# Half of one attention's value projection moved into its pairs, and an exponential reordered in the other

**Profiler page.** The page is one execution under the profiler, slowest core; times in us unless marked ns, Lnnn a source line. Parts: engine busy times, 40 slices in busy tenths (PEclk is TensorE's granted clock), DMA queues, the critical chain, the costliest instruction groups (busy, mean ns, idle before and its releaser), DMA issues.

```text
span 2498.6 us, 44760 instructions; the slowest of 8 cores (2464.0 to 2498.6 us)
## 1 busy us (share of the span) xinstructions
PE 2244.8 (90%) x13492; PEld 994.4 (40%) x13492; DVE 1406.5 (56%) x2644; ACT 1160.6 (46%) x1416; POOL 646.3 (26%) x789
## 2 busy tenths in 40 slices
PE   5889999999788999889998989997889999999996
PEld 2323333333234444444544443332444444445432
DVE  4667777776365562333336976775565623333377
ACT  2289999999912114444440113667121144445300
POOL 2100000000021114444435531000211144444463
PEclk9989999999999999999999999997999999999999
DMA  7253333322274446676659653100744466766586
GB/s 165 68 79 58 52 54 58 52 45 50 43 219 136 84 113 200 195 223 177 193 149 232 206 168 52 27 10 1 223 132 84 115 198 207 231 201 182 173 261 214
DMA packets 120898, 332.91 MB, mean 133 GB/s; under 512 B 31200, under 2 KB 31456, under 8 KB 115808
## 3 DMA queue, kind: packets, MB, share of 16 engines
q0 software_dynamic: 71568, 202.51, 35.2%
q1 hardware_dynamic: 49104, 127.54, 14.5%
HBM read 505.07 MB, written 109.05 MB: 246 GB/s over the span
## 4 chain that ended last, share of the span: by engine, by line
PE 60%; DVE 13%; DMA 11%; issue 7%; ACT 7%; POOL 1%; DVEq 1%; another core or an unknown queue 0%; SPq 0%; ACTq 0%; POOLq 0%
PE PP L823 16%; PE PP L862 10%; PE PP L580 8%; DVE xt L493 6%; PE PP L615 6%; PE PP L636 5%; ACT E L678 5%; PE PP L898 5%; DMA SL<-wbf,wrow_i 5%; PE PP L451 3%; PE PP L852 2%; DMA xt<-x 2%; DVE xt L481 2%; PE PP L660 2%; DVE stats L500 2%
## 5 line engine op out<-in xcount | busy, mean ns | idle before, releaser
L678 ACT ACTIVATE E<-PP,bias 128x1024 bf16<-128x1024 f32 (+1 forms) x608 | 633.0, 1111 | 106.9 <-PE PP L615 89.3
L823 PE MATMUL PP<-XT,SGU 128*128 128x512 bf16 x2048 | 477.5, 383 | 4.1 <-DVE HH L1154 3.8
L862 PE MATMUL PP<-SL,XGT 128*128 128x512 bf16 x1280 | 308.2, 384 | 39.2 <-DMA SL<-wbf,wrow_i 29.9
L823 PEld LDWEIGHTS PP<-XT,SGU 128*128 128x128 bf16 x2048 | 200.7, 99 | 248.0 <-issue 14.8
L1162 DVE TENSOR_TENSOR hb<-sil,PP 128x256 bf16<-128x256 bf16 x160 | 67.4, 421 | 380.3 <-ACT sil L923 366.5
L615 PE MATMUL PP<-Q,K 64*128 64x512 bf16 (+2 forms) x1376 | 241.7, 367 | 33.2 <-ACT E L678 29.5
L636 PE MATMUL PP<-E,ones 128*64 128x512 bf16 (+1 forms) x1216 | 228.8, 399 | 34.7 <-ACT num L687 23.1
L580 PE MATMUL PP<-XT,wqk 128*128 128x512 bf16 x960 | 254.8, 383 | 0.2
L1212 POOL DMA_INDIRECT SL<-wbf,wrow_i x160 | 160.8, 1005 | 336.9 <-PE PP L898 307.6
L421 PE MATMUL PP<-SDW,HH 128*128 128x512 bf16 x1024 | 234.3, 387 | 12.3 <-DVE xt L481 3.9
L532 ACT COPY XT<-PP 128x1024 bf16<-128x1024 bf16 x64 | 64.8, 1012 | 339.6 <-PE PP L431 339.6
(11 more groups left out here) (170 smaller groups left out, 2709.0 us busy)
## 6 DMA issues: line engine op xcount, KB each, us to landing
yd<-Y SPq DMA_DIRECT2D x160, 256.0 KB
wbf<-wexp POOLq DMA_DIRECT2D x48, 512.0 KB, 6.2
x<-xt SPq DMA_DIRECT2D x48, 512.0 KB
xt<-x SPq DMA_DIRECT2D x48, 512.0 KB
xt<-xin SPq DMA_DIRECT2D x32, 512.0 KB
SGU<-sgu POOLq DMA_DIRECT2D x32, 512.0 KB
xnd<-xn SPq DMA_DIRECT2D x32, 256.0 KB, 2.7
SDW<-sd POOLq DMA_DIRECT2D x32, 256.0 KB, 6.3
```

Of the source, the lines that this page charges most:

```text
L678: e.activation(E[n % 6][:].rearrange("p (h q) -> p h q", h=2)[:, :, lo:QC], PP[n % 2][:].rearrange("p (h q) -> p h q", h=2)[:, :, lo:QC], ...
L823: mm = e.matmul(P[b + m // 8], SGU[hc % 2][:, m * 128:m * 128 + 128], XT[:, cc * S + qc * QC:cc * S + qc * QC + QC], start=(cc == 0), stop ...
L862: mm = e.matmul(P[4 + i % 2], XGT[i % 2][:, cc * 128:cc * 128 + 128], SL[i % 4][:, cc * 512:cc * 512 + 512], start=(cc == 0), stop=(cc == 7))
```

**Starting point.**

| | before |
|---|---|
| median of 3 runs, us | 2522.72 |
| the profiled execution's own time, us | 2500.11 |
| its span on the slowest core, us (all cores: 2464.0 to 2498.6) | 2498.6 |
| TensorE (PE) busy, us | 2244.8 (90%) |
| VectorE (DVE) busy, us | 1406.5 (56%) |
| ScalarE (ACT) busy, us | 1160.6 (46%) |
| GpSimd (POOL) busy, us | 646.3 (26%) |
| chain that ended last, by engine | PE 60%, DVE 13%, DMA 11%, issue 7%, ACT 7% |

**Task.**

```python
def attn_a(x):                     # 16 heads of 64
    q, k = rope(x @ w_q.T), rope(x @ w_k.T)
    v = x @ w_v.T
    coefs = softmax(q @ k.T / sqrt(64), axis=-1)
    coefs = where(causal, coefs, 0.0)
    return (coefs @ v) @ w_o.T
def attn_b(x):                     # 16 heads of 64
    mask = where((j <= i) & (j >= i - 256), 0.0, -1e9)
    return (softmax(q @ k.T / 8 + mask, axis=-1) @ v) @ Wo.T
...
x = x + attn_a(layernorm(x))
x = x + ffn(layernorm(x))          # shared expert, and 4 of 16 routed experts
x = x + attn_b(layernorm(x))
x = x + ffn(layernorm(x))
```

**Modification.** In stage 0 only the first 512 columns of `V` are made, in banks 6 and 7 by turns, and ScalarE copies both; only that half of the weights is loaded first. The other 512 columns (heads of pairs 4 to 7) are made tile by tile in the last 15 steps of pairs 0 to 3 of the first attention, four matmuls at a time, and copied by VectorE; the output weights are loaded into `WVO` from pair 4. In the second attention ScalarE's two copies out of a group stand ahead of the exponential of the same step, with the inverse behind it. In stage 2 the first half of a tile's value product waits for ScalarE's copy alone and the second for VectorE's.

```diff
--- before.py
+++ after.py
@@ -145,6 +145,8 @@
         p, k = n // per, n % per
         if n < total:
             yield "scores", n
+        if a and n < total:
+            yield "exp", n
         if 1 <= n <= total:
             yield "mask", n - 1
         for m in ((n - 3, n - 2) if a and n % 2 else () if a else (n - 2,)):
@@ -157,6 +159,10 @@
                 g = 4 * steps[m][0] + steps[m][1]
                 yield "copyout", g
                 pending += ([("recip", (g, i)) for i in range(4)] if a else []) + [("finish", g)]
+        if not a and n < total:
+            yield "exp", n
+        if not a and n >= 2 and steps[n - 2][4]:
+            yield "inverse", 4 * steps[n - 2][0] + steps[n - 2][1]
         if p + ahead < CC and n < total:
             if a and k < 48 and k % 2 == 0:
                 u, r = k // 6, k % 6
@@ -168,6 +174,9 @@
                     yield "rope", (p + 1, u, r // 2)
         if a and p + 1 < CC and n < total and k >= 54 and k % 2 == 0 and k < 62:
             yield "chain", (p + 1, (k - 54) // 2)
+        if a and p < 4 and k >= 49 and k % 2:
+            j = (k - 49) // 4
+            yield "vhalf", (4 * p + j, 6 if j in (0, 3) else 7, 4 * ((k - 49) // 2 % 2))
         if not a and n < total:
             if p + ahead < CC:
                 for m in range(64 * k // 12, 64 * (k + 1) // 12):
@@ -302,7 +311,7 @@
         return {n: nc.alloc_semaphore(n) for n in names}
 
     ts = sems("const", "fill", "wvo", "rwl", "xl0", "xl1", "xl2", "xs0", "xs1", "xs2", "ad", "cm", "st", "mvs", "eps",
-              "rs", "xns", "xd0", "xd1", "tr", "te", "vp", "va", "vd", "lg", "pr", "g0", "g1", "g2", "g3", "g4", *[f"g{i}" for i in range(5, 16)], "cast")
+              "rs", "xns", "xd0", "xd1", "tr", "te", "vp", "va", "vd", "vq", "ve", "wvh", "lg", "pr", "g0", "g1", "g2", "g3", "g4", *[f"g{i}" for i in range(5, 16)], "cast")
     ATT = ("w0", "w1", "cs", "u", "ra", "ue", "rb", "qk", "sqs", "cn", "cr", "ct", "cx", "cbm", "bia",
            "nd", "bp", "bsq", "sc", "ex", "mk", "pv", "ev", "rc", "ao")
     FFN = ("gs0", "gs1", "sdl", "gate", "up", "si", "mu", "sig", "self", "msk", "pfx", "hot", "mark", "tok",
@@ -443,12 +452,15 @@
                     vt = 16 * (ph // 2) + tt
                     if tt == 0:
                         e.wait_ge(ts["wvo"], 128 + 256 * (ph // 2))
-                    else:
-                        e.wait_ge(ts["va"], vt)
-                        e.wait_ge(ts["vd"], vt)
-                    for half in range(2):
+                    if ph == 0 and tt >= 2:
+                        e.wait_ge(ts["va"], tt - 1)
+                    for half in range(2 if ph else 1):
+                        if ph and tt and half == 0:
+                            e.wait_ge(ts["va"], vt)
+                        if ph and tt and half == 1:
+                            e.wait_ge(ts["vd"], tt)
                         for cc in range(CC):
-                            mm = e.matmul(P[6 + half], XT[:, cc * S + tt * 128:cc * S + tt * 128 + 128],
+                            mm = e.matmul(P[6 + (half if ph else tt % 2)], XT[:, cc * S + tt * 128:cc * S + tt * 128 + 128],
                                           WVO[:, cc * H + half * QC:cc * H + half * QC + QC],
                                           start=(cc == 0), stop=(cc == CC - 1))
                         mm.then_inc(ts["vp"], 1)
@@ -469,9 +481,8 @@
     def vector_tiles(e, ph):
         for t in range(NT + 5):
             n = 16 * ph + t
-            if ph in (0, 2) and 4 <= t < NT + 4:
-                vt = 16 * (ph // 2) + t - 4
-                e.wait_ge(ts["vp"], 2 * vt + 2)
+            if ph == 2 and 4 <= t < NT + 4:
+                e.wait_ge(ts["vp"], 16 + 2 * (t - 4) + 2)
                 e.tensor_copy(V[:, (t - 4) * H + QC:(t - 4) * H + H], P[7]).then_inc(ts["vd"], 1)
             if t < NT:
                 x = xt[n % 3][:]
@@ -522,9 +533,8 @@
         for t in range(NT + 4):
             n = 16 * ph + t
             if ph in (0, 2) and t >= 4:
-                vt = 16 * (ph // 2) + t - 4
-                e.wait_ge(ts["vp"], 2 * vt + 1)
-                e.copy(V[:, (t - 4) * H:(t - 4) * H + QC], P[6]).then_inc(ts["va"], 1)
+                e.wait_ge(ts["vp"], 16 + 2 * (t - 4) + 1 if ph else t - 3)
+                e.copy(V[:, (t - 4) * H:(t - 4) * H + QC], P[6 if ph else 6 + t % 2]).then_inc(ts["va"], 1)
             if 2 <= t < NT + 2:
                 m = n - 2
                 e.wait_ge(ts["tr"], m + 1)
@@ -554,7 +564,7 @@
 
     def tensor_attn(e, T):
         s, a = T.s, T.a
-        read_by = {6: (ts["va"], 16 * (T.k + 1)), 7: (ts["vd"], 16 * (T.k + 1))}
+        read_by = {6: (ts["va"], 16 * (T.k + 1)), 7: (ts["va"], 16) if a else (ts["vd"], 16)}
         masks = 0
 
         def fill(bank, sem, count):
@@ -581,6 +591,17 @@
                                   start=(cc == 0), stop=(cc == CC - 1))
                 if hi == CC:
                     mm.then_inc(s["u"], 1)
+            elif ev == "vhalf":
+                t, bank, lo = d
+                if lo == 0:
+                    if t == 0:
+                        e.wait_ge(ts["wvh"], 128)
+                    fill(bank, ts["ve"], t + 1)
+                for cc in range(lo, lo + 4):
+                    mm = e.matmul(P[bank], XT[:, cc * S + t * 128:cc * S + t * 128 + 128],
+                                  WVO[:, cc * H + QC:cc * H + H], start=(cc == 0), stop=(cc == CC - 1))
+                if lo:
+                    mm.then_inc(ts["vq"], 1)
             elif ev == "chain":
                 p, i = d
                 bank = 6 + (i + (not a)) % 2
@@ -625,7 +646,10 @@
                 if n == 0:
                     e.wait_ge(ts["te"], T.te0 + 16)
                     e.wait_ge(ts["va"], 16 * (T.k + 1))
-                    e.wait_ge(ts["vd"], 16 * (T.k + 1))
+                    if not a:
+                        e.wait_ge(ts["vd"], 16)
+                if a and n == 256:
+                    e.wait_ge(ts["ve"], 16)
                 e.wait_ge(s["ex"], n + 1)
                 if kind != "full" and kind != "ones":
                     masks += 1
@@ -666,7 +690,7 @@
     def scalar_attn(e, T):
         s, a = T.s, T.a
         for ev, d in T.walk():
-            if ev == "scores":
+            if ev == "exp":
                 n = d
                 p, qc, j, first, last, kind, segs = T.steps[n]
                 if first and qc == 0:
@@ -685,6 +709,8 @@
                     e.wait_ge(s["ao"], g)
                 e.activation(den[:], P[5], AF.Ln, scale=2.0 ** 50).then_inc(s["ev"], 1)
                 e.copy(num[:], P[4]).then_inc(s["ev"], 1)
+            elif ev == "inverse":
+                g = d
                 e.wait_ge(s["ev"], 2 * g + 1)
                 e.activation(rcp[:], den[:], AF.Exp, bias=ln50, scale=-1.0).then_inc(s["rc"], 1)
 
@@ -727,6 +753,10 @@
             if ev == "rope":
                 p, u, i = d
                 vector_rope(e, T, p, u, i, P[6 + u % 2])
+            elif ev == "vhalf" and d[2]:
+                t, bank, lo = d
+                e.wait_ge(ts["vq"], t + 1)
+                e.tensor_copy(V[:, t * H + QC:t * H + H], P[bank]).then_inc(ts["ve"], 1)
             elif ev == "chain":
                 p, i = d
                 pb = P[6 + (i + (not a)) % 2]
@@ -1286,6 +1316,11 @@
         for cc in range(CC):
             e.dma_start(out=WVO[:, cc * H:cc * H + H], in_=ap[name][cc]).then_inc(ts["wvo"], 16)
 
+    def gpsimd_av(e, half, sem):
+        for cc in range(CC):
+            w0 = cc * H + half * QC
+            e.dma_start(out=WVO[:, w0:w0 + QC], in_=ap["av"][cc][:, half * QC:half * QC + QC]).then_inc(sem, 16)
+
     def gpsimd_pair(e, T, p):
         if p >= 2:
             e.wait_ge(T.s["u"], 8 * (p - 1))
@@ -1339,17 +1374,19 @@
             last_row = e.alloc_register("last_row")
             e.reg_mov(last_row, NE * 128 - 1)
             e.wait_ge(ts["const"], 32)
-            gpsimd_vo(e, "av")
+            gpsimd_av(e, 0, ts["wvo"])
             for n in range(NT):
                 gpsimd_rstd(e, n)
                 if n == 2:
                     e.dma_start(out=rw[:], in_=ap["rw"]).then_inc(ts["rwl"], 16)
                     gpsimd_pair(e, TA, 0)
                     gpsimd_pair(e, TA, 1)
-            e.wait_ge(ts["vp"], 32)
-            gpsimd_vo(e, "ao")
+            gpsimd_av(e, 1, ts["wvh"])
             gpsimd_bias(e, TA, 0)
             for p in range(CC):
+                if p == 4:
+                    e.wait_ge(ts["vq"], 16)
+                    gpsimd_vo(e, "ao")
                 if p + 2 < CC:
                     gpsimd_pair(e, TA, p + 2)
                 for i in range(6):
@@ -1366,7 +1403,7 @@
                 gpsimd_rstd(e, n)
             gpsimd_ffn(e, 0, last_row)
             gpsimd_sums(e, 0)
-            e.wait_ge(ts["vp"], 64)
+            e.wait_ge(ts["vp"], 48)
             gpsimd_vo(e, "bo")
             gpsimd_bias(e, TB, 0)
             gpsimd_pair(e, TB, 2)
```

**Estimate beforehand.** TensorE's value product was taken to bound the first tiles, ScalarE's exponentials the quarters receiving the moved work. Savings of 28 + 14 + 3 less 15 lost gave 30 us, so 2493 us, range 2468 to 2516.

**Effect.** New time over old: 0.9932, so faster.

| | before | after |
|---|---|---|
| median of 20 runs each, us | 2517.02 | 2499.57 |
| after to before | | 0.9932, 95% interval 0.9903 to 0.9961 |
| span of the profiled execution, slowest core, us | 2498.6 | 2494.3 |

The account below looks back on a forecast made before the run.

Parts of the forecast that it names:

- The outcome held likeliest: Whole kernel: faster by over 1%, chance 0.57, against 0.38 for within 1% and 0.05 for slower.
- First tiles: Tiles before the first attention: halving TensorE's value product and moving its copy to ScalarE saves 28 us.
- First attention: Last quarter of pairs 0 to 3: the moved 128 matmuls overrun TensorE's free time, 15 us lost.
- Second attention: Copying before the exponential removes most of TensorE's 21.4 us of waits for ScalarE's copies: 14 us saved.
- Third tile stage: Separate waits for the two halves of the value product save about 3 us.
- The feared way to slower: Pairs 0 to 3: TensorE stalls at shared-bank refills behind VectorE's reciprocals, 52 us lost, kernel at 2553 us; slower had chance 0.05.

**Why the prediction was right in direction and too large.**

The main cause of the measured outcome: the moved value product is a wash. It takes 28.4 us off the first tiles and costs 27.1 us in pairs 0 to 3 of the first attention, and 1.0 behind them. With the move alone the kernel took 0.9993 of the time before (0.9955 to 1.0032), and its first attention ended within 1 us of the old place. The gain that the traces can place comes from the other two edits: without the move pairs 0 to 5 of the second attention gained 10.6 us, its last two lost 3.7, and TensorE's waits of some 1.5 us for VectorE's copies in the third tile stage were gone. That kernel's total, 0.9968 (0.9925 to 1.001), is by itself not clear of no change.

I forecast 30 us; measured were 17 (10 to 24). The outcome held likeliest, faster by over 1%, did not come: 0.68% is within 1%, which had a chance of 0.38. That the time came within 7 us of the forecast is in part luck, as the stretches that the change touches gave 8.5 us and not 30.

**First tiles: 28 us forecast, 28.4 measured, in part by luck.** The forecast said that 52 us of TensorE's work and waits would go, but that normalisation, rope and the input ring would take over at about 4 us per tile. That mechanism held: the tiles came 4.0 to 4.3 us apart on the eight cores, VectorE waited 24.7 us there for input tiles on the slowest core, and TensorE, after its first tile, 12.8 us for normalised ones. But the forecast's own figures, 4.56 us per tile falling to 4 and 8 us for the weights, make 17 us and not 28. The 4.56 us held only between two tiles without query and key products; with these, at every fourth tile, the tiles before came 5.5 to 5.7 us apart, so about 1.5 us per tile went, 22 in all. Waiting for half the weights was to save 8 us; the first value matmul started only 4.4 us earlier (median of the cores).

**First attention: 15 us lost forecast, 27.1 measured. This step failed.** It took 3.5 us of TensorE as free in the last quarter of each of pairs 0 to 3 (the last 16 exponentials, which were given the moved matmuls), estimated from 40 us of the last pair with TensorE busy 30.45, and "a little" for waits on the shared banks.

- The quarter itself, read from the trace before, has TensorE busy 14.48 of 16.70 us: 2.22 free, not 3.5. The matmuls add 6.66 us of busy time where 7.2 was forecast. So 4.4 us overrun per pair, 18 in all, where I had 3.7 and 15.
- The Trainium skill, in "TensorE: Matmul & The Clock Gate", section "Wait — 56ns, not 53.3ns?", gives 215.7 ns from start to start for a matmul of 512 columns at 2.4 GHz; 32 of them make 6.9 us, an estimate. The measured 6.66 us lies 4% below it.
- The waits are not little. Three times per pair TensorE, in order, waits 0.62, 0.62 and 0.76 us for a 0.69 us copy out of a bank that it needs again with only one pair of score matmuls between. With the banks and steps set apart these waits were gone and pairs 0 to 3 were 8.8 us shorter.
- The two terms make 18 + 9 = 27 us, all of the loss. With half of the matmuls left out pairs 0 to 3 fell by 11.6 us.

**Second attention: 14 us saved forecast, 6.4 measured. This step failed too.** It took the 21.4 us that TensorE waited for ScalarE's copies as if nearly all lay in pairs with side work (projections of a later pair). Split by pairs on the same core, from 1560 us up to the start of pair 6 and behind it:

```profile
PE PP L636 <- ACT num L687: 11.3, 20, 0.7
PE PP L636 <- ACT num L687: 10.0, 7, 1.6
```

The first part goes, and pairs 0 to 5 gain 10.5 us. The second part stays (9.5 us before and 9.9 after on another core), and pairs 6 and 7, which have no projections beside them, lose 4.1 us. The forecast did say that the later exponentials hurt there, but priced it too low. With the old order in these two pairs alone, 3.6 of the 4.1 us came back.

**Third tile stage: 3 us forecast, 1.8 measured.** The stretch alone hardly stands clear of its scatter between kernels (223.0 to 225.3 us with the split waits, 225.2 and 226.2 without). What the trace shows is that TensorE's waits for VectorE's value copies there, 1.4 to 1.6 us on each core, are gone: the term was about twice too large.

**The feared way to slower** was 52 us lost in pairs 0 to 3, with waits behind VectorE's reciprocals. The waits exist, but none of them is longer than 0.8 us, about one copy, and half the feared price was measured.

The stretches that the change touches sum to 28.4 - 27.1 - 1.0 + 10.5 - 4.1 + 1.8 = 8.5 us, below the timed 17 and just under its interval. The rest would have to lie in the two stretches that the change doesn't touch, expert blocks and tiles above all. Summed on each core, they took 1356 us before and 1352 after (medians of the cores), and between 1352 and 1359 in six kernels with the same code there; with half of the moved product left out it was 1369. Whether some of it is a real gain stays open.

**What to carry to other kernels.**

Before moving work into another stage as side work, read the busy time of the bounding engine in the very steps that are to take it: here 2.2 us were free in a quarter that was given 6.7. TensorE, which works in order, paid nearly the whole of a buffer's copy (waits of 0.62 to 0.76 us for 0.69 us) where the buffer's next use stood one short step behind, so alternate the users and put more steps between. An order that favours one engine is right only where that engine sets the pace: copies ahead of the exponential gained 10.5 us where TensorE had projections to fill it and lost 4.1 where ScalarE's work had nothing beside it.

**What the runs showed of the hardware that was not expected.**

With less work TensorE also spent more of the first tiles at the lower clock: between 30 and 60 us the granted clock was 1.00 before on all eight cores, and 0.83 to 0.94 after. On the slowest cores TensorE was busy 28.01 us of this stretch before; after it was busy 21.50 us, with waits for normalised tiles of 4.48, 0.63 and 3.39 us. Behind the first of them eight value matmuls took 3.41 us, the 1.2 GHz level; in a dense stretch later they took 1.73, the 2.4 GHz level. The Trainium skill says of this in "TensorE: Matmul & The Clock Gate", section "What's actually happening", that "the default state is throttled, and activity releases the throttle"; the trace agrees, with these two durations. Between 60 and 90 us the two kernels no longer differ: 0.89 to 1.00 before and after.

An input tile of 512 KB took 7.6 and 8.1 us to land within the first 32 us, while weights were loading beside it, and 3.7 us at 53 us. Halving the early weights did not take that away: these transfers stand on the chain of waits there after the change. That the weights make the difference was not tested.
